# Two products of constants ahead of each slot's scores by query in the last attention

**Trace summary.** How to read it: one execution, slowest core, us unless ns; L and a number is a source line. 1 busy time by engine, 2 the same in 40 slices (tenths; PEclk the granted TensorE clock), 3 DMA queues, 4 the chain that set the end, 5 groups by cost and what they waited for, 6 DMA issues and landing times. The chain is left out here.

```text
span 2031.4 us, 32063 instructions
## 1 busy us (share of the span) xinstructions
PE 1392.7 (69%) x12362; PEld 967.0 (48%) x12362; DVE 1366.3 (67%) x2054; ACT 751.0 (37%) x1092; POOL 409.5 (20%) x588
## 2 busy tenths in 40 slices
PE   0788279999999932888888732498424788130898
PEld 0455156666666621556555511266313445120797
DVE  6465347777777767676777778356586675869565
ACT  1244236677676731333333221245321455010110
POOL 6233232222222100222222200333102000000221
PEclk9799579999999976999999955689756799565899
DMA  2232322232232301000000000122001220110242
GB/s 67 48 57 41 94 63 88 84 91 86 83 95 83 92 16 48 1 1 1 1 1 1 1 11 26 32 50 51 12 0 47 48 49 17 61 21 0 89 144 86
DMA packets 115183, 95.88 MB, mean 47 GB/s; under 512 B 44180, under 2 KB 98516, under 8 KB 114132
## 3 DMA queue, kind: packets, MB, share of 16 engines
q1 hardware_dynamic: 114020, 92.63, 17.2%
q0 software_dynamic: 1024, 1.32, 0.3%
HBM read 33.23 MB, written 3.15 MB: 18 GB/s over the span
## 5 line engine op out<-in xcount | busy, mean ns | idle before, releaser
L588 ACT ACTIVATE Pt<-bank 128x1024 f32<-128x1024 f32 (+1 forms) x384 | 366.1, 953 | 184.5 <-PE bank L532 182.2
L644 DVE TENSOR_REDUCE l0f_Mf<-bank 128x4 f32<-128x1024 f32 x192 | 234.5, 1221 | 108.3 <-PE bank L511 108.3
L552 PE MATMUL bank<-Pt,V 128*32 128x256 f32 (+1 forms) x3072 | 203.9, 386 | 9.8 <-POOL Pt L393 8.5
L1104 POOL TENSOR_TENSOR Psum<-Pt 128x512 f32<-128x512 f32 x64 | 81.1, 1267 | 315.3 <-ACT Pt L1223 315.3
L552 PEld LDWEIGHTS bank<-Pt,V 128*32 128x32 f32 x3072 | 83.2, 113 | 85.6 <-issue 30.6
L393 POOL TENSOR_SCALAR_AFFINE_SELECT Pt<-Pt 128x512 f32<-128x512 f32 x128 | 81.5, 637 | 209.7 <-ACT Pt L588 209.7
L834 PE MATMUL bank<-ident,Qf 128*128 128x128 f32 x64 | 14.4, 417 | 153.7 <-SPq L244 91.5
L1271 DVE RECIPROCAL st<-bank 128x256 f32<-128x256 f32 x64 | 112.0, 1749 | 6.9 <-PE bank L1184 6.8
L532 PE MATMUL bank<-l0f_QK 64*128 64x256 f32 x768 | 97.6, 333 | 19.6 <-DMA l0f_QK<-l0f_NMrow 19.0
L1246 DVE TENSOR_TENSOR qk_lo<-bank,qk_hi 128x512 fp32r<-128x512 f32 x64 | 44.1, 689 | 97.0 <-ACT qk_hi L1215 97.0
L644 DVE TENSOR_REDUCE l2x_Mf<-bank 128x4 f32<-128x1024 f32 x64 | 77.0, 1222 | 40.4 <-PE bank L511 40.2
(11 more groups left out here) (363 smaller groups left out, 3398.5 us busy)
## 6 DMA issues: line engine op xcount, KB each, us to landing
l0f_QK<-l0f_Z SPq DMA_DIRECT2D x288, 128.0 KB, 2.4
l2x_QK<-l2x_Z SPq DMA_DIRECT2D x96, 128.0 KB
Wup<-in_L_upT SPq DMA_DIRECT2D x16, 512.0 KB, 3.4
l0x_QK<-l0x_Z SPq DMA_DIRECT2D x48, 128.0 KB
Wdn<-in_L_downT SPq DMA_DIRECT2D x16, 256.0 KB, 3.6
Aup<-in_L_aupT SPq DMA_DIRECT2D x16, 128.0 KB, 3.5
l0f_QK<-l0f_NMrow SPq DMA_DIRECT2D x96, 4.0 KB
WeT<-in_L_WeT SPq DMA_DIRECT2D x1, 1280.0 KB
```

The lines of the kernel that those rows point to most:

```text
L552: last = pe.matmul(bank[4][32 * x:32 * x + 32, o + q0:o + S], Va[:, 2 * n + k, 4 * j + x, :], Pp[:, (f + x // 2) % 4, x % 2, k * S:k * S + ...
L588: act.activation(Pp[:, g % 4, :, 0:w], banks[:, 2:4, 0:w], ACT.Exp, scale=L.scale).then_inc(exp_done, 1)
L644: d.tensor_reduce(m, A.rearrange("p h (t k) -> p h t k", t=2), AX, ALU.max).then_inc(max_done, 1)
L1104: e.tensor_tensor(Psum[:, q % 2], Pp[:, q % 4, :, 0:S], Pp[:, q % 4, :, S:2 * S], ALU.add).then_inc(key_sum, 1)
```

**Starting point.**

| what | value |
| --- | --- |
| time, median of 3 | 2031.66 us |
| profiled execution, its time / its span | 2033.33 us / 2031.4 us |
| TensorE busy in the span | 1392.7 us (69%) |
| VectorE busy | 1366.3 us (67%) |
| ScalarE busy | 751.0 us (37%) |
| mean granted TensorE clock | 0.846 |

**Task.**

```python
Q = (query @ Wq.T + bq).reshape(B, SQ, H, Dh).transpose(0, 2, 1, 3)
K = (key_value @ Wk.T + bk).reshape(B, SKV, H, Dh).transpose(0, 2, 1, 3)
V = (key_value @ Wv.T + bv).reshape(B, SKV, H, Dh).transpose(0, 2, 1, 3)
scores = jnp.einsum('bhqd,bhkd->bhqk', Q, K) / scale
weights = jax.nn.softmax(scores, axis=-1)
attn = jnp.einsum('bhqk,bhkd->bhqd', weights, V)
return attn @ Wo.T + bo
...
x = x + jnp.tanh(g_xattn[3]) * _L3_xattn_ref(_layernorm(x, axis=-1), ctx_1024, ...)
```

**Modification.** A tile `busy` of 128 x 512 BF16 ones is filled once at the start. In the flow that is neither the node flow nor causal, which is L3's alone, TensorE multiplies it by the BF16 identity twice in each slot, once into each of the two banks, after the wait on `max_done` and ahead of the scores. The scores' first products open the banks anew (`start` at t = 0), so nothing of the constants is read.

```diff
+        busy = sb("busy", [P, 2 * S], BF16)
...
                     elif g > Pb + 1:
                         pe.wait_ge(max_done, g - 1)
+                    if not L.node and not L.causal:
+                        for x in range(2):
+                            pe.matmul(bank[L.first(j) + x], identb[:, :], busy[:, :], start=True, stop=True,
+                                      skip_group_check=True)
                     for t in range(2):
                         w = P if L.causal and t == 0 else S
                         for x in range(2):
...
             v.link(v.eng.tensor_copy(identb[:], ident[:]))
+            v.link(v.eng.memset(busy[:], 1.0))
```

**Forecast.** The prediction took TensorE as the limit of L3's flow, then the loop through banks 2-3. Constants cost 18 us, the clock returns about 3 us, leaving +15 us: 2046 us, range 2035 to 2055 us.

**After the run.** New time over old: 1.0072, so slower.

The kernel with the constants takes 2047.44 us (median of 5 runs, 2040.79 to 2053.68) against 2031.66 us (5 runs, 2028.95 to 2035.83): a ratio of 1.0072, 95% interval 1.0043 to 1.0102, slower by 9 to 21 us. In a later set the kernel before took 2034.3 us (31 runs, 2021.04 to 2045.18), so medians of few runs are good to a few us only. The profiled execution took 2053.68 us, span 2052.0, the slowest of its five.

What follows compares the result with a forecast made beforehand.

Steps and rivals of the forecast that it cites:

- TensorE sets the pace, and what is added behind the products with the values delays the exponential in full: L3's flow: TensorE busy 80.4 of 95.8 us; behind values' products its 1.58 us exceeds ScalarE's 1.02, so additions delay exponentials fully.
- A pair costs 0.43 us: Each slot's two constants, 1,024 columns on TensorE, cost an estimated 0.43 us at full clock, about 0.85 us at half.
- Six of eight slots have no slack, two hide the pair: Per unit, four slots behind values' products, one behind output transposes, one behind input transposes pay 0.43 us: 18 us in total.
- The clock gives back 3 us in the stretch at its start: In the 17 us stretch at clock 0.50, constants keep the clock up; eight slots shorten some 0.35 us each, about 3 us.
- The other side, a full clock that lets idle time hide the constants (2027 us): Clock full from the flow's start, most constants fit TensorE's 15.4 idle us: about 2027 us; faster by over 0.2%, chance 0.09.

**Why the prediction was right, and where its steps were off.**

A unit is one sequence, its slots are numbered 0 to 7. Ahead of slots 1, 3, 5 and 7 TensorE forms the products with the values, ahead of slot 0 it transposes inputs, ahead of slots 2 and 6 outputs; ahead of slot 4 nothing stands.

The main cause of the slowdown is shown: TensorE works through 1,024 added columns in each slot while ScalarE's exponential waits for the scores by key behind them. At full clock a unit of eight slots takes 17.98 us in place of 15.28. With the constants cut to 16 columns, everything else kept, it takes 15.87; with full constants only in slots 4 and 6, 15.52; with them in the other six, 17.93.

The account of the flow, from first to last exponential (123.6 us before, 137.3 after): six units at 2.70 us and the seventh at 2.26 make 18.5 us of cost. Before, three units ran partly at half clock and took 18.71, 16.68 and 16.75 us against 15.28, a loss of 6.3 us; after, one took 19.51 against 17.98, a loss of 1.5. So 4.8 us came back, and 13.7 us are left. Another 0.6 us fell ahead of the first exponential, where the prediction expected nothing; it can't be put down to the constants, as that piece took 12.8 us before, 13.4 after, and 13.8 with no constants in the first unit. The flow's 14.3 us lie in the interval of 9 to 21 us by which the kernel grew; the median's 15.8 us can't be split finer, since code that is the same in all kernels varied: the first maximum came at 1578 us before, 1580 after, and 1570 to 1580 in the six other kernels; the time behind the last exponential was 317 us before, 321 after, and 312 to 322 in the others.

- **TensorE sets the pace, and what is added behind the products with the values delays the exponential in full.** Right for the slots behind such products: slots 3 and 7 grew by 0.53 and 0.54 us, slot 5 by 0.54, and slot 1 by 0.54 in the seventh unit, where nothing else reached it. TensorE's summed work as such is not the pace: in slots 4 and 6 alone the pairs, 1.06 us at 0.53 each, lengthened a unit by 0.24 us.
- **A pair costs 0.43 us.** Too small by 0.10 us behind the products with the values, where the next product starts 0.53 us behind the pair's start; behind transposes the scores by query come 0.43 us later than before. With 16 columns a pair costs 0.14 us, so 0.39 to 0.40 us belong to 992 columns, about 0.40 ns each, and the rest comes with the two products however short they are. The estimate counted columns only: 0.43 us is 1,024 columns divided by 2.4 GHz, and doesn't follow from the durations of 0.219 and 0.50 us that it stands beside. The Trainium skill, TensorEngine Tiling (Array Packing), section Key Properties, says that a change of tiling mode, as from the whole array to its halves here, drains TensorE; the runs show the 0.14 us but can't say how much of it is that.
- **Six of eight slots have no slack, two hide the pair.** This step failed. The prediction counted one slot behind transposes of outputs where a unit has two, and took the slots behind transposes to be like those behind the products with the values. Slot 0, behind the transposes of inputs, grew by 0.00 us, slots 2 and 6, behind those of outputs, by 0.07 each, and slot 4 by 0.00. Before the change TensorE still waited 0.19 us for ScalarE ahead of the scores by key in slot 0, which started 0.69 us behind those by query and took 0.50 us; with the pair they start 0.34 us behind and take 0.42 us. That hid the pair. Slot 6 is not free by itself: with constants in slots 4 and 6 alone it grew by 0.24 us.
- **What two of these slots didn't pay, one paid twice.** Slot 1 grew by 0.96 us where 0.43 was forecast: 0.53 from its own pair, and 0.43 from slot 0's, which reach it through VectorE's maximum, VectorE's next step (the low parts of the next inputs, which empty PSUM bank 5) and that bank, which TensorE's next transposes need. With constants in slot 0 alone, slot 0 stayed at 1.70 us and slot 1 went from 3.30 to 3.73. In the seventh unit, which has no such low parts, slot 1 took 1.98 us before, 1.99 with constants in slot 0 alone, and 2.52 with all of them. The forecast looked at each slot by itself and missed this chain; the trace before showed it, as TensorE's wait of 1.23 us for VectorE ahead of the transposed maxima. The errors cancel: the pair priced too low in four slots (+0.4 us a unit), slots 2 and 6 at 0.14 together where 0.43 was forecast (-0.3), and slot 0's 0.43 us paid in slot 1. 2.58 us a unit were forecast, 2.70 measured.
- **The clock gives back 3 us in the stretch at its start.** Right in kind, too small in size. The half-clock stretch shrank from 24 to 6.8 us and the first unit's loss from 3.4 us to nothing; two later dips of 3.4 us, at 1.4 us each, became one. What counts is the work beside the scores by key, by one trace of each kernel: with no constants in the first unit the clock was full from 1593 us to the last exponential and the first unit of exponentials took 17.97 us; with constants in the first unit alone the flow was no shorter, 137.4 us against 136.4. It needs the columns: with all constants cut to 16 columns 4.5 us were still lost. The size of the return is loose, as five kernels with no or few full constants beside the scores by key lost 3.3 to 7.0 us.
- **The other side, a full clock that lets idle time hide the constants (2027 us), didn't come about.** The clock rose, the kernel with constants from the second unit on lost nothing at all to it, and its first to last exponential still took 135.8 us against 123.6. The half clock cost 6.3 us in the trace before, and the constants cost 18.5.

So 2046 us against 2047.44 measured owes its closeness in part to luck: to errors that cancel among the slots, and to parts of the kernel outside the flow that vary by several us. In the flow, 18 us of cost were forecast and 18.5 came, and 3 us of return against 4.8.

**What to carry to other kernels.**

Products issued to keep TensorE's clock up are nearly free only where it waits for another engine, and there they bought nothing: in slots 4 and 6 alone they cost 0.24 us a unit and the half clock still cost 6.0 us. Placed in each slot ahead of work that a later engine waits for, they cost their columns nearly in full, here 18.5 us against the 4.8 us that the better clock gave back. To price such an insertion, go slot by slot to what waits last, and then follow the delayed result through the other engines to the next shared buffer: a slot that hides the delay itself can hand it on to the next one. Check against the list of events what stands ahead of each slot. Slack is to be measured start to start between products, as their shown durations overlap.

**What the runs showed of the hardware.**

- A dense neighbourhood didn't guard the clock against short dips. In the flow before, TensorE was busy for 42.1 of 51 us at full clock and then fell to 0.50 for 3.4 us in two units, in slot 1, around the end of its wait of 1.2 us for VectorE; in other units the same wait had no dip. Such a unit took 16.7 us in place of 15.28. With constants from the second unit on there was none in 116 us at 103.6 us busy, and with them in all but slots 4 and 6 none in 129 us at 107.4 us busy. That is one trace of each; with constants in all slots one dip was left.
- The clock stayed full while only the constants and the scores by query ran, 8.0 us busy of 12 (constants in the first unit alone), and fell 5.6 us in where the constants were missing there, 1.9 us busy.
- A 512-column BF16 product shows 0.379 us and a 16-column one 0.173 us, though two of the first delay what follows by 0.53 us and two of the second by 0.14.
